# Quantised activations stored untransposed as int16 and turned by DMA on load, with the first projections placed earlier

### What is the reference?

```python
xn = _layernorm(x, axis=-1)                     # x: [4, 4096, 1024] float32
x = x + attn(xn, ...) + ffn(xn, ...)

def _act_quant(x):
    scale = 127.0 / jnp.clip(jnp.max(jnp.abs(x), axis=-1, keepdims=True), 1e-05)
    xq = jnp.clip(jnp.round(x * scale), -128.0, 127.0) / scale
    ...
def _bitlinear(x, w):                           # w is rounded to -1, 0, 1 times a scale
    return jnp.einsum('bsi,oi->bso', _act_quant(x), _weight_quant(w))

# ffn: 1024 -> 4096 -> 1024
gate = jax.nn.silu(_bitlinear(x, w_gate))
up = _bitlinear(x, w_up)
return _bitlinear(gate * up, w_down)

# attn: windowed local attention (16 heads of 64, window 128), mixed by a gate
# with a remote attention to 64 pooled tokens; projections q, k, v, rq, rkv, rout, out
pooled = x.reshape(B, nlat, chunk, D).mean(axis=2)
```

### What does the change do?

Quantised own tiles are written by ScalarE as int16, by tokens, straight into `xqt` and stored so; the turn on TensorE, its evacuation and the fp16 identity are gone. The FFN's loads of `XQ` become DMA transposes of int16, and VectorE casts each loaded tile in place to bf16, the first four in the last round of the attention stage. x loads that waited for the turn (`xqt_mm`) wait for the quantisation (`xr_ready`). PSUM banks 6 and 7 are free of the turned tiles; the projections of the first two tiles, which came after the fifth, sixth and seventh group, are spread over the third to sixth group, and their evacuations on VectorE move along.

```diff
-    xq_scr = nc.dram_tensor("xq_scr", [NT, 128, D], BF16, kind="Internal").ap()
+    xq_scr = nc.dram_tensor("xq_scr", [NT, 128, D], I16, kind="Internal").ap()
...
-    xqt = AT("xqt", [128, 4, D], BF16, XR0)
+    xqt = AT("xqt", [128, 4, D], I16, XR0)
...
                 if is_own(j - NXB):
-                    e.wait_ge(xqt_mm, j - NXB)
+                    e.wait_ge(xr_ready, j - NXB)
                 else:
                     e.wait_ge(xn_ready, j - NXB + 1)
             e.dma_start(out=xb[j % NXB][:, :],
                         in_=x_src(j)).then_inc(x_in[j % NXB], 16)
             i = j - NXB - 1
             if 0 <= i < NT:
-                e.wait_ge(xq_evac, i + 1)
+                e.wait_ge(xr_ready, i + 1)
                 e.dma_start(out=xq_scr[i, :, :], in_=xqt[:, i % 4, :]
                             ).then_inc(xq_out[i % 4], 16)
...
-            if g == 5:
+            if g == 3:
                 e.wait_ge(const_in, 16 * 10)
                 e.tensor_scalar(out=qkb[:, 0:8], in0=qkb[:, 0:8],
                                 scalar1=0.125, scalar2=None, op0=Alu.mult)
                 e.tensor_scalar(out=rqb[:, :], in0=rqb[:, :],
                                 scalar1=0.125, scalar2=None,
                                 op0=Alu.mult).then_inc(bias_ready, 1)
-                k_copy(e, pb[0], 0, 0)
-                k_copy(e, pb[1], 1, 0)
+                v_copy(e, pb[6], 0, 0)
+                v_copy(e, pb[7], 1, 0)
+            elif g == 4:
+                k_copy(e, pb[6], 0, 0)
+                k_copy(e, pb[7], 1, 0)
+            elif g == 5:
+                k_copy(e, pb[6], 0, 1)
+                k_copy(e, pb[7], 1, 1)
+                e.wait_ge(bias_ready, 1)
+                q_copy(e, pb[0], 0, 0)
+                q_copy(e, pb[1], 1, 0)
             elif g == 6:
-                v_copy(e, pb[2], 0, 0)
-                v_copy(e, pb[3], 1, 0)
-                k_copy(e, pb[0], 0, 1)
-                k_copy(e, pb[1], 1, 1)
-            elif g == 7:
-                e.wait_ge(bias_ready, 1)
-                q_copy(e, pb[6], 0, 0)
-                q_copy(e, pb[7], 1, 0)
                 v_copy(e, pb[2], 0, 1)
                 v_copy(e, pb[3], 1, 1)
                 e.wait_ge(gd_step, 63)
                 e.wait_ge(zero_ready, 1)
-                rq_copy(e, pb[0], 0, 0, False, False)
-                rq_copy(e, pb[1], 1, 1, True, False)
+                rq_copy(e, pb[6], 0, 0, False, False)
+                rq_copy(e, pb[7], 1, 1, True, False)
...
-        def xq_copy(i):
-
-            e.wait_ge(xqt_mm, i + 1)
-            if i >= 4:
-                e.wait_ge(xq_out[i % 4], 16 * (i // 4))
-            e.activation(out=xqt[:, i % 4, :], in_=pb[6 + i % 2].bitcast(F16),
-                         func=AFT.Copy, bias=-H_OFF).then_inc(xq_evac, 1)
...
-                for j in GROUPS[g - 1]:
-                    if is_own(j):
-                        xq_copy(j - 1)
...
             for k, j in enumerate(js):
                 if j >= 3:
...
                 e.wait_ge(xn_ready, js[-1] + 1)
             for k, j in enumerate(js):
                 if is_own(j):
-                    e.activation(out=xb[j % NXB][:, :], in_=xb[j % NXB][:, :],
-                                 func=AFT.Copy, scale=sq[:, b, k:k + 1],
-                                 bias=C_H).then_inc(xr_ready, 1)
+                    i = j - 1
+                    if i >= 4:
+                        e.wait_ge(xq_out[i % 4], 16 * (i // 4))
+                    e.activation(out=xqt[:, i % 4, :], in_=xb[j % NXB][:, :],
+                                 func=AFT.Copy, scale=sq[:, b, k:k + 1]
+                                 ).then_inc(xr_ready, 1)
...
-            for j in js:
-                if is_own(j):
-                    i = j - 1
-                    e.wait_ge(xr_ready, i + 1)
-                    if i >= 2:
-                        e.wait_ge(xq_evac, i - 1)
-                    bank = pb[6 + i % 2].bitcast(F16)
-                    halves = xb[j % NXB][:, :].bitcast(F16).rearrange(
-                        "p (n two) -> p n two", two=2)
-                    for c in range(8):
-                        sl = slice(128 * c, 128 * c + 128)
-                        inst = e.transpose(bank[:, sl], halves[:, sl, 0],
-                                           identh[:, :])
-                    inst.then_inc(xqt_mm, 1)
-            if g == 4:
+            if g == 2:
+                e.wait_ge(wv_in, 16)
+                v_chunk(e, pb[6], 0, 0).then_inc(v_mm, 1)
+                v_chunk(e, pb[7], 1, 0).then_inc(v_mm, 1)
+            elif g == 3:
+                e.wait_ge(wk_in, 16)
+                e.wait_ge(v_evac, 1)
+                qk_chunk(e, pb[6], 1024, 0, 0).then_inc(k_mm, 1)
+                e.wait_ge(v_evac, 2)
+                qk_chunk(e, pb[7], 1024, 1, 0).then_inc(k_mm, 1)
+            elif g == 4:
+                e.wait_ge(k_evac, 1)
+                qk_chunk(e, pb[6], 1024, 0, 1).then_inc(k_mm, 1)
+                e.wait_ge(k_evac, 2)
+                qk_chunk(e, pb[7], 1024, 1, 1).then_inc(k_mm, 1)
                 e.wait_ge(x_evac, NT + 1)
-                e.wait_ge(wk_in, 16)
-                qk_chunk(e, pb[0], 1024, 0, 0).then_inc(k_mm, 1)
-                qk_chunk(e, pb[1], 1024, 1, 0).then_inc(k_mm, 1)
-                e.wait_ge(wv_in, 16)
-                v_chunk(e, pb[2], 0, 0).then_inc(v_mm, 1)
-                v_chunk(e, pb[3], 1, 0).then_inc(v_mm, 1)
+                e.wait_ge(wq2_in, 16)
+                qk_chunk(e, pb[0], 0, 0, 1).then_inc(q_mm, 1)
+                qk_chunk(e, pb[1], 0, 1, 1).then_inc(q_mm, 1)
             elif g == 5:
-                e.wait_ge(k_evac, 1)
-                qk_chunk(e, pb[0], 1024, 0, 1).then_inc(k_mm, 1)
-                e.wait_ge(k_evac, 2)
-                qk_chunk(e, pb[1], 1024, 1, 1).then_inc(k_mm, 1)
-                e.wait_ge(xq_evac, NT)
-                e.wait_ge(wq2_in, 16)
-                qk_chunk(e, pb[6], 0, 0, 1).then_inc(q_mm, 1)
-                qk_chunk(e, pb[7], 0, 1, 1).then_inc(q_mm, 1)
-            elif g == 6:
-                e.wait_ge(v_evac, 1)
                 v_chunk(e, pb[2], 0, 1).then_inc(v_mm, 1)
-                e.wait_ge(v_evac, 2)
                 v_chunk(e, pb[3], 1, 1).then_inc(v_mm, 1)
                 e.wait_ge(k_evac, 3)
                 e.wait_ge(gd_step, 56)
-                vgate_chunk(e, pb[0], 0).then_inc(rq_mm, 1)
+                vgate_chunk(e, pb[6], 0).then_inc(rq_mm, 1)
                 e.wait_ge(k_evac, 4)
                 e.wait_ge(wrq_in, 16)
-                rq_chunk(e, pb[1], 1)
-                vgate_chunk(e, pb[1], 1).then_inc(rq_mm, 1)
+                rq_chunk(e, pb[7], 1)
+                vgate_chunk(e, pb[7], 1).then_inc(rq_mm, 1)
...
         for t in range(4):
-            e.dma_start(out=XQ[:, t, :, :].rearrange("p a n -> p (a n)"),
-                        in_=xq_scr[t, :, :]).then_inc(xqf_in[t], 16)
+            e.dma_start_transpose(out=XQ[:, t, :, :].bitcast(I16),
+                                  in_=xq_scr[t, :, :]
+                                  ).then_inc(xqf_in[t], 16)
         pieces(NT, 0, 10)
...
+            if not now:
+                for i in range(4):
+                    cast_xq(e, i)
...
+    def cast_xq(e, t):
+        e.wait_ge(xqf_in[t % 4], 16 * (t // 4 + 1))
+        xp = XQ[:, t % 4, :, :].rearrange("p a n -> p (a n)")
+        e.tensor_copy(xp, xp.bitcast(I16)).then_inc(xq_cast, 1)
...
         def load_xq(t):
             e.wait_ge(u_mm, gu_no(t - 4, 7) + 1)
-            e.dma_start(out=XQ[:, t % 4, :, :].rearrange(
-                "p a n -> p (a n)"),
-                in_=xq_scr[t, :, :]).then_inc(xqf_in[t % 4], 16)
+            e.dma_start_transpose(out=XQ[:, t % 4, :, :].bitcast(I16),
+                                  in_=xq_scr[t, :, :]
+                                  ).then_inc(xqf_in[t % 4], 16)
...
+                    if t >= 2:
+                        cast_xq(e, t + 2)
...
+                if nt == 3 and t + 2 < NT:
+                    cast_xq(e, t + 2)
...
-                    e.wait_ge(xqf_in[t], 16)
+                    e.wait_ge(xq_cast, t + 1)
                 gate_up(t, nt)
         for t in range(GRP, NT):
-            e.wait_ge(xqf_in[t % 4], 16 * (t // 4 + 1))
+            e.wait_ge(xq_cast, t + 1)
```

More of the change, by code:

```diff
@@ L11 @@
 BF16 = mybir.dt.bfloat16
-F16 = mybir.dt.float16
 I16 = mybir.dt.int16
@@ L30 @@
 NEG = -1.0e9
-C_H = 12609024.0
-H_OFF = 1536.0
 EPS = 1e-5
@@ L66, in build_nc @@
     identb_in = din("identb_in", [128, 128], BF16)
-    identh_in = din("identh_in", [128, 128], F16)
     poolz_in = din("poolz_in", [128, 196], BF16)
@@ L74, in build_nc @@
     y = nc.dram_tensor("y", [T, D], F32, kind="ExternalOutput").ap()
-    xq_scr = nc.dram_tensor("xq_scr", [NT, 128, D], BF16, kind="Internal").ap()
+    xq_scr = nc.dram_tensor("xq_scr", [NT, 128, D], I16, kind="Internal").ap()
     attn_scr = nc.dram_tensor("attn_scr", [NT, 128, D], F32, kind="Internal").ap()
     def nbytes(shape, dt):
```

(21 more changed lines are left out.)

### Where does the old version spend its time?

One profiled execution on the slowest core, in us unless ns is written; L12 is line 12 of the kernel. 1 busy time (PEld: TensorE's weight loads), 2 busy tenths in 40 slices (PEclk: granted clock), 3 DMA queues, 4 the chain that ended last, 5 costly groups with the idle time before them and its releaser, 6 DMA issues.

```text
span 1272.6 us, 23369 instructions; the slowest of 8 cores (1258.4 to 1272.6 us)
## 1 busy us (share of the span) xinstructions
PE 1082.5 (85%) x8196; PEld 599.8 (47%) x8196; DVE 682.1 (54%) x1364; ACT 591.4 (46%) x961; POOL 181.0 (14%) x166
## 2 busy tenths in 40 slices
PE   0504868888988989846899999999999999999997
PEld 0302546675666667632344444444444444444443
DVE  3575757776888878763676533423343334323321
ACT  0829537676677777556896612321132112221300
POOL 1088001211121121110000000000000000000011
PEclk9857879999999999977999999999999999999999
DMA  9996487887787787547995521222122221221064
GB/s 207 205 266 184 134 209 217 239 261 189 229 260 223 228 256 231 167 140 256 267 288 174 99 59 41 74 51 75 31 70 50 75 44 49 66 66 34 34 140 109
DMA packets 122451, 190.86 MB, mean 150 GB/s; under 512 B 74080, under 2 KB 76384, under 8 KB 122336
## 3 DMA queue, kind: packets, MB, share of 16 engines
q1 hardware_dynamic: 111216, 162.10, 45.8%
q0 software_dynamic: 11120, 27.27, 8.8%
HBM read 162.07 MB, written 20.97 MB: 144 GB/s over the span
## 4 chain that ended last, share of the span: by engine, by line
PE 68%; DVE 9%; DMA 6%; issue 6%; SPq 5%; ACT 4%; DVEq 1%; POOL 0%; ACTq 0%; PEldq 0%; PEld 0%; POOLq 0%
PE psum L1650 15%; PE psum L1652 15%; PE psum L1667 9%; PE psum L1664 9%; PE psum L303 7%; PE psum L1019 5%; PE psum L311 4%; DMA slab<-wg_l 3%; SPq L403 3%; DMA xq_scr<-xqt 2%; SPq L420 2%; ACT slab L1518 1%; PE psum L901 1%; DMA slab<-wu_l 1%; PE psum L326 1%
## 5 line engine op out<-in xcount | busy, mean ns | idle before, releaser
L1650 PE MATMUL psum<-WG,XQ 128*128 128x512 fp8e4 x1024 | 390.8, 382 | 13.3 <-DVE H L1583 12.9
L1652 PE MATMUL psum<-WU,XQ 128*128 128x512 fp8e4 x1024 | 390.7, 382 | 0.0
L1526 ACT ACTIVATE sg_sb<-psum,gsc 128x512 f32<-128x512 f32 x128 | 87.5, 684 | 373.1 <-PE psum L1650 373.1
L1583 DVE SCALAR_TENSOR_TENSOR H<-psum,usc,sg_sb 128x512 f32<-128x512 f32 x128 | 96.0, 750 | 306.6 <-ACT sg_sb L1526 306.3
L1664 PE MATMUL psum<-WD,xh 128*128 128x512 fp8e4 x512 | 194.0, 379 | 0.0
L1667 PE MATMUL psum<-WD,xh 128*128 128x512 fp8e4 x512 | 194.0, 379 | 0.0
L1650 PEld LDWEIGHTS psum<-WG,XQ 128*128 128x128 bf16 x1024 | 100.7, 98 | 139.6 <-issue 21.5
L1652 PEld LDWEIGHTS psum<-WU,XQ 128*128 128x128 bf16 x1024 | 100.6, 98 | 121.1 <-issue 3.0
L303 PE MATMUL psum<-XN,Wqkv 128*128 128x128 bf16 x2112 | 133.7, 223 | 27.7 <-DVE lsf L1238 22.4
L303 PEld LDWEIGHTS psum<-XN,Wqkv 128*128 128x128 bf16 x2112 | 124.3, 100 | 31.5 <-issue 31.5
L1588 DVE TENSOR_REDUCE hmax<-H 128x1 f32<-128x512 f32 x128 | 87.8, 686 | 13.6 <-DVE H L1583 0.5
(11 more groups left out here) (195 smaller groups left out, 1414.0 us busy)
## 6 DMA issues: line engine op xcount, KB each, us to landing
slabA<-wd_l SPq DMA_DIRECT2D x36, 512.0 KB, 8.7
slabA<-wu_l SPq DMA_DIRECT2D x27, 512.0 KB, 8.3
slab<-wg_l SPq DMA_DIRECT2D x24, 512.0 KB, 7.5
slab<-wu_l SPq DMA_DIRECT2D x24, 512.0 KB, 6.2
slabA<-wg_l SPq DMA_DIRECT2D x21, 512.0 KB, 8.6
slabB<-wd_l SPq DMA_DIRECT2D x19, 512.0 KB, 9.0
xb<-x_own SPq DMA_DIRECT2D x16, 512.0 KB, 28.8
xb<-x_other SPq DMA_DIRECT2D x16, 512.0 KB, 9.3
```

The lines of the kernel that those rows point to most:

```text
L1526: e.activation(out=sg_sb[:, i % 2, :], in_=pb[i % 2][:, :], func=AFT.Silu, scale=gsc[:, t:t + 1]).then_inc(silu_ready, 1)
L1583: e.scalar_tensor_tensor(out=hp, in0=pb[2 + i % 2][:, :], scalar=usc[:, t:t + 1], in1=sg_sb[:, i % 2, :], op0=Alu.mult, op1=Alu.mult).then ...
L1650: gi = e.matmul(bg[:, :], XQ[:, t % 4, kk, :], WG[:, nt, kk, :], start=(kk == 0), stop=(kk == 7))
L1652: ui = e.matmul(bu[:, :], XQ[:, t % 4, kk, :], WU[:, nt, kk, :], start=(kk == 0), stop=(kk == 7))
```

### How long did it take before?

| what | value |
| --- | --- |
| median of 3 timed runs (lowest to highest) | 1315.52 us (1278.32 to 1328.93) |
| the profiled execution's own time | 1274.11 us |
| its span, core 3, the slowest | 1272.6 us |
| spans of the 8 cores | 1258.4 to 1272.6 us |
| PE busy / DVE busy / ACT busy / POOL busy | 85% / 54% / 46% / 14% |
| first stage, 0 to about 163 us: DMA share in 0-40, 80-100, 140-160 us | 0.96, 1.08, 0.18 |
| TensorE in 60-80, 80-100, 140-160 us, busy us of 20 | 0.00, 3.93, 18.75 |
| DMA share in 600-640, 700-740 us | 0.94, 0.41 |
| TensorE in 600-640, 700-740 us, busy us of 40 | 34.76, 40.00 |

### Did it help?

The kernel now needs 0.92% more time.

The changed kernel is slower. Its median is 1293.43 us against 1282.7 us of the kernel before on the same chip, and the ratio is 1.0092 with a 95% interval of 1.0064 to 1.0121, which is 11.8 us of 1282.7. The ratio leaves out the slow runs, 1374.54 us of the changed kernel, in which one die had a granted TensorE clock of 0.88 and the other of 0.94, and 1315.52 and 1328.93 us of the kernel before; the others have a mean of 1292.0 us after and 1280.1 us before.

A forecast was written before the change was run, and what follows sets the result against it. The prediction took the opening stage as bound by ScalarE, held by xqt slots waiting for stores behind a saturated DMA. Stage +7 us (5 and 2) and seam +1 make +8 on 1278, so 1286 us, range 1270 to 1330.

The forecast's parts named there:

- the blocked copies: Opening stage, ScalarE: the next group's copies and square root wait behind the fourth store, third group some 5 us late; +5 us.
- VectorE's longer round: Opening stage: VectorE loses its 9.73 us lead, its round about 18.5 us against ScalarE's 16.9 us per group before; +2 us.
- the seam to the FFN: Between attention and FFN: four transposing loads (3.2 us to landing against 2.7) and four casts of about 0.4 us; +1 us.
- The 18.5 us forecast for VectorE's round: Opening stage: 13.9 us from reciprocal to next variance, plus four subtractions and two moved projection copies at 0.69 us.
- more copies also stand ahead of the last group: End of the opening stage, VectorE: more copies come before the last group; no size of its own given.
- The later transposes and casts: Rest of the FFN, bound by TensorE: twelve more transposes and casts hide there, adding nothing to the sum.
- The strongest way to the other side: Opening stage: stores land earlier, ScalarE gains 4 us in each of three groups; 12 us less, about 1266 us; faster overall 0.2.

### Why the prediction had the cause and missed the size

**Main cause.** The kernel became slower because, in the first stage, ScalarE's wait for the four `xqt` slots moved ahead of the next group's square root and XN copies. With only the quantisation put back behind those copies, the ratio fell from 1.0092 to 1.0038 and the stage ended at 163.7 us instead of 172.9. The second reason is the new place of the first projections; with both put back the kernel took 0.9983 of the time before and the stage ended at 158.7 us. A third, smaller part is the four transposing loads ahead of the FFN, which hold SyncE's queue: with plain loads in their place the attention stage ended 2.8 us sooner after the first load, and the gain in the total, 1.8 us, was not clear of noise.

**Direction and mechanism: right in the main.** The prediction called slower the likeliest case, with a chance of 0.44, and gave it +8 us: 5 for the blocked copies, 2 for VectorE's longer round and 1 for the seam to the FFN. It said that ACT would stop near 52 us behind the stores, that 3.7 us of copies would then lie behind the fourth store, that the third group would come some 5 us late, and that VectorE would lose its lead and become the limit. The trace has ACT idle from 50.5 us for 29.8 us, the copies at 95.6 us, the third group at 99.2 us instead of 96.6, and ACT waiting 2 to 3.5 us for VectorE in each group after that. The third group was only 2.6 us late, not 5 (3.2 in the mean of the eight cores): behind the last store's landing ACT needed 3.8 us more than before, which is what the copies and the square root take, and that store landed 1.3 us sooner on this core. The loss grew to 5.6 us by the fifth group, through VectorE. The 18.5 us forecast for VectorE's round, from one reciprocal to the next, came out as 18.5 and 18.3 us, but partly by luck: the terms named for it, 13.9 us and six operations of 0.69 us, add up to 18.0, and the first of the two rounds holds no moved copy; its small operations took longer instead (15.7 us from reciprocal to variance, not 13.9).

**The step that failed: the term of 2 us for VectorE, which was worth 7.** On the slowest cores VectorE's longer rounds cost 3.0 us between the third and the fifth group, and the stretch from there to the end of the stage another 4.3 us; for the latter the prediction had a clause, "more copies also stand ahead of the last group", and no price. It priced the moved copies by their own 0.69 us. In fact VectorE has to wait for the matmuls: after the fifth group PE runs four projections, k of the second tile and q of the first, for 7.96 us, and VectorE can take one result each 1.78 us, so that the next group's statistics began at 150.5 us and not at 140.2. From the fifth group to the end of the stage it took 37.1 us instead of 32.9, so 4.3 us, and with the projections put back alone the stage ended 5.4 us earlier. In the mean of the eight cores this stretch is 33.1 us before, 36.6 in the changed kernel and 36.7 with the order alone put back, but 33.4 with the projections put back and 33.6 with both, so it goes with the place of the projections and not with the order. The stage as a whole lost 9.7 us where 7 were forecast. That these two numbers lie so near is in part luck: the first term was too large by 2.4 us (5 against 2.6), the second too small by 5.3 (2 against 7.3).

**The seam to the FFN: right in place, too small.** The prediction gave it 1 us, from the landing times (3.2 against 2.7 us) and four casts. It looked at when the data arrives and not at how long SyncE is held, though the kernel before could show it: its 64 transposing loads of `xh` held the queue for 1.26 us each in the median. Four transposing loads took the queue for 5.52 us instead of 1.74, the weight pieces behind them went out later, and the attention stage ended 3.4 us later relative to the loads (31.0 against 27.6 us). With plain loads in their place this was 28.2 us, and PE's idle time at the start of the FFN fell from 12.3 to 9.7 us. The Trainium skill has under "Advanced Engine Details and Errata", section "X-Bar Transpose (TRN2)", that transposing DMAs are as fast as regular ones. In the landing time the trace is 0.8 us above that (3.5 against 2.7 us for 256 KB, from issue to landing), and the issue took three times as long (median of the four 1.30 against 0.42 us each); here the measurement decides.

**The attention stage: not in the sum.** It took 2.2 us longer in the mean of the eight cores, where the prediction had nothing. No run shows why.

**The later transposes and casts: right.** Twelve of each lie in the FFN, where PE was to hide them. Its idle time from 160 to 560 us after the start of the FFN is 0.0 us in both kernels, and between 120 and 160 us 0.7 us against 0.0.

**The strongest way to the other side did not come.** It had the kernel 12 us faster and needed the stores to land earlier because x loads wait with them. The last slot came free at 94.4 us instead of 95.7, and that was all.

**The number.** The forecast was 1286 us, as 1278 + 8; the measured median is 1293.43 us. The range, 1270 to 1330, holds it. The difference has two main parts. The change cost 11.8 us instead of 8. And the base was the lowest run of the kernel before, 1278 us, where the runs that enter the ratio have a mean of 1280.1 us and all five a median of 1282.7 us; held against that median, 1286 us is a loss of only 3.3 us.

### What carries over to other kernels?

Where an evacuation with a buffer wait is folded into an earlier step, look at what stands behind that wait in the engine's program order; a shorter program with the wait one step earlier can be slower, and moving the wait back behind the independent work took 9 us off this stage. Price a copy out of PSUM by when its matmuls end, not by its own duration, above all when the engine that copies also computes what the next group needs. For a load ahead of a stream on the same queue, count the time for which it holds the queue as well as its landing.

### What did the runs show of the hardware?

Ahead of the FFN, a DMA transpose of a 128x1024 int16 tile held SyncE's queue for 1.26 to 1.50 us on the slowest core (1.22 to 1.27 us for the twelve later ones), a plain load of the same 256 KB 0.33 to 0.43 us. This is three times as long, though the median time from issue to landing was only 0.8 us longer. The Trainium skill, "DMA: Bandwidth & Descriptors", section "Issuing engines are not separate DMA queues", says that the time to initiate a DMA "is usually small relative to the DMA itself"; here it is 1.3 of 3.5 us, and not small.

PE's granted clock in the first 20 us of the FFN, mean of the eight cores, was 0.80 in the changed kernel and 0.84 before. The chip has levels of 1.2 and 2.4 GHz; the mean falls as a longer part of the stretch is spent at the lower one. Two windows of the slowest cores, first of before and then of after, with the busy time of PE first and the granted clock behind POOL:

```profile
595.00:605.00 10.00, 6.45 (x16) 2.15 (x16) 2.29 (x4) 4.17 (x5) 0.00 (x0) 0.66 0.89 279
```

```profile
605.00:615.00 10.00, 3.65 (x11) 1.41 (x12) 3.33 (x7) 3.96 (x4) 0.00 (x0) 0.54 0.42 100
```

The second is emptier: PE was busy for 3.65 us of 10 and DMA for a share of 0.42, as no weight piece had been issued between 596.2 and 608.7 us. Both windows begin in a gap in which PE stood idle, for 11.4 us after and 6.1 us before, and in both the granted clock fell to the lower level within that gap. With plain loads the mean clock was 0.83. The longer gap and the longer stretch at the lower level came together here; what the latter cost by itself was not measured.
